# One more expert's down-projection in three f32r passes, and GpSimd's gate sum ahead of its x_decay

**Profile.** The page is one execution under the profiler, slowest core; times in us unless marked ns, Lnnn a source line. Parts: engine busy times, 40 slices in busy tenths (PEclk is TensorE's granted clock), DMA queues, the critical chain, the costliest instruction groups (busy, mean ns, idle before and its releaser), DMA issues.

```text
span 225.3 us, 3064 instructions
## 1 busy us (share of the span) xinstructions
PE 216.5 (96%) x890; PEld 143.1 (64%) x890; DVE 190.4 (85%) x454; ACT 171.5 (76%) x291; POOL 53.5 (24%) x48
## 2 busy tenths in 40 slices
PE   8899999999989999999999999999999979999993
PEld 8585465474746666676656766677656736675562
DVE  3797979989989998989989898989989798984574
ACT  2896986947699687996889787996789728934771
POOL 0002045222440226220550226220550125000010
PEclk9999999999999999999999999999999999999998
DMA  6990073003600255002920146003720247003901
GB/s 188 330 307 8 12 263 139 1 3 119 265 0 1 76 181 206 0 0 87 288 90 0 64 137 258 3 1 89 282 90 3 63 118 280 0 4 94 338 36 57
DMA packets 10129, 25.25 MB, mean 112 GB/s; under 512 B 1408, under 2 KB 3456, under 8 KB 9984
## 3 DMA queue, kind: packets, MB, share of 16 engines
q1 hardware_dynamic: 9680, 24.78, 32.4%
q10 hardware_dynamic: 432, 0.27, 0.4%
HBM read 22.42 MB, written 2.62 MB: 111 GB/s over the span
## 4 chain that ended last, share of the span: by engine, by line
DVE 30%; DMA 19%; PE 19%; ACT 18%; issue 10%; POOL 2%; SPq 1%; DVEq 0%; POOLq 0%; ACTq 0%
DMA gates<-gate_dram 12%; DMA gate_dram<-gate_T 7%; DVE h_shared L694 6%; ACT L278 5%; ACT gated_hi L373 5%; DVE x L602 4%; PE bank L1088 4%; PE bank L939 3%; ACT bank L360 3%; DVE h_gated L704 2%; PE bank L933 2%; ACT silu L349 2%; POOL x_decay L486 2%; PE bank L934 1%; PE bank L935 1%
## 5 line engine op out<-in xcount | busy, mean ns | idle before, releaser
L933 PE MATMUL bank<-x_hi,w_hi 128*128 128x512 f32 x105 | 55.4, 527 | 0.4 <-DVE w_lo L803 0.2
L278 ACT ACT_TABLE_LOAD x39 | 50.0, 1283 | 1.4 <-PEq L1220 0.7
L704 DVE TENSOR_TENSOR h_gated<-bank,gates 128x512 f32<-128x512 f32 x56 | 37.3, 682 | 7.8 <-DMA gates<-gate_dram 5.2
L360 ACT ACTIVATE bank<-bank 128x512 f32<-128x512 f32 x56 | 32.4, 581 | 12.2 <-PE bank L935 11.3
L935 PE MATMUL bank<-x_lo,w_hi 128*128 128x512 f32 x105 | 41.4, 394 | 0.0
L934 PE MATMUL bank<-x_hi,w_lo 128*128 128x512 f32 x105 | 41.4, 394 | 0.0
L1088 PE MATMUL bank<-h_gated,w_down 128*128 128x512 f32 x72 | 35.5, 594 | 0.4 <-DVE h_gated L704 0.4
L1042 PE MATMUL bank<-h_shared,w_down 128*128 128x512 f32 x64 | 30.3, 595 | 1.2 <-DVE h_shared L694 1.2
L933 PEld LDWEIGHTS bank<-x_hi,w_hi 128*128 128x128 f32 x105 | 19.7, 188 | 14.6 <-issue 8.7
L934 PEld LDWEIGHTS bank<-x_hi,w_lo 128*128 128x128 f32 x105 | 19.8, 189 | 10.3 <-issue 7.7
L694 DVE SCALAR_TENSOR_TENSOR h_shared<-silu,bank 128x512 f32<-128x512 f32 x32 | 21.7, 679 | 3.0 <-ACT silu L349 2.6
(11 more groups left out here) (158 smaller groups left out, 386.7 us busy)
## 6 DMA issues: line engine op xcount, KB each, us to landing
gates<-gate_dram SPq DMA_DIRECT2D x32, 512.0 KB, 5.4
out_T<-out_sb SPq DMA_DIRECT2D x7, 256.0 KB, 2.0
x_all<-in_xT SPq DMA_DIRECT2D x1, 1280.0 KB, 10.3
u_in<-in_uD SPq DMA_DIRECT2D x8, 128.0 KB, 3.1
x_all<-in_xT SPq DMA_DIRECT2D x3, 256.0 KB, 4.4
w_raw<-in_r1T SPq DMA_DIRECT2D x1, 512.0 KB, 6.7
w_down<-in_r2T SPq DMA_DIRECT2D x1, 512.0 KB, 8.3
gate_dram<-gate_T SPq DMA_DIRECT2D x8, 64.0 KB
```

Of the source, the lines that this page charges most:

```text
L278: nc.scalar.preload_act_table_set(name)
L360: nc.scalar.activation(UP[e][:], UP[e][:], ACT.Gelu).then_inc(gelu_ready, 1)
L704: tt(h_gated[k % NH][:], UP[e][:], gates[g % 2][:, e * N:(e + 1) * N], ALU.mult).then_inc(h_gated_ready, 1)
L933: nc.tensor.matmul(out, w_hi[:, w, :], hi, start=True, stop=False)
```

**Timings so far.**

| | before |
|---|---|
| time, median of 3 (lowest to highest) | 227.41 us (226.8 to 228.1) |
| the profiled execution: time, span | 227.04 us, 225.3 us |
| TensorE busy | 216.5 us (96%) |
| VectorE busy | 190.4 us (85%) |
| ScalarE busy | 171.5 us (76%) |
| GpSimd busy | 53.5 us (24%) |
| TensorE and VectorE busy in the 27 us from 121 to 148 | 26.90 us, 24.57 us |
| start of x1 of groups 3, 4 and 5 on VectorE | 86.40, 111.88, 137.21 us |
| x1 sum on VectorE: shortest, median, longest of 7 | 682, 1610, 1679 ns |
| starts of split downs on TensorE, one after the other | 215.50, 216.19, 216.89 us |
| two f32 downs on TensorE, and what follows them | start 218.57 us, next start 220.28 us |
| VectorE's wait for silu ahead of h_shared at 99.67 | 0.50 us |
| TensorE's wait for x2 ahead of linear at 99.22 | 0.15 us |

**Reference program.**

```python
# layer 0: gated recurrence
forget_norm = forget_gate / (forget_gate + input_gate + EPS)
new_info = input_norm * candidate
hidden = jnp.cumsum(scaling * new_info, axis=1) + jnp.exp(log_cumprod) * initial_hidden[:, None, :]
x = x + hidden
# layer 1: two shared experts, eight routed experts, two of them chosen per token
for e in range(N_SHARED):
    h = jax.nn.silu(x_flat @ s_w1[e].T) * (x_flat @ s_w3[e].T)
    shared_out = shared_out + h @ s_w2[e].T
...
for e in range(N_EXPERTS):
    h = jax.nn.gelu(x_flat @ r_w1[e].T, approximate=False)
    routed_out = routed_out + h @ r_w2[e].T * gates_full[:, e:e + 1]
x = x + (shared_out / N_SHARED + routed_out) / (N_SHARED + TOP_K)
# layer 2: a linear layer with a low-rank part per sequence and gelu; layer 3: a mask; both added to x
```

**Modification.** Expert 6 joins the experts whose down-projection runs as three f32r matmuls, from group 1 on. Its gated_hi copy goes to ScalarE behind the gelu of expert 7, its gated_lo subtraction to VectorE behind the gated tile of expert 7. GpSimd sums the gates of group g+2 before it makes x_decay of group g+1, no longer after. Two tiles that only the first group uses take the memory of x2 and x3.

```diff
--- before.py
+++ after.py
@@ -17,7 +17,7 @@
 NH = 6
 HALF = N // 2
 KEPT = 128
-MIDDLE = (2, 3, 4, 5)
+MIDDLE = (2, 3, 4, 5, 6)
 NM = len(MIDDLE)
 APART = 4
 
@@ -92,8 +92,6 @@
         forget_norm = sb("forget_norm", [128, N])
         inp_cand = sb("inp_cand", [128, N])
         new_info = sb("new_info", [128, N])
-        scaling = sb("scaling", [128, N])
-        retained = sb("retained", [128, N])
         rate = sb("rate", [128, GB * PAD])
         carry = sb("carry", [128, GB * PAD])
         pad_one = sb("pad_one", [128, GB * PAD])
@@ -130,6 +128,7 @@
         u_in = [sb(f"u_in{p}", [GB * R, N]) for p in range(2)]
         w_eff = [sb(f"w_eff{p}", [128, N]) for p in range(2)]
         x3 = sb("x3", [128, N])
+        scaling, retained = x2, x3
         x2_gain = hidden
         out_sb = sb("out_sb", [128, N])
 
@@ -510,9 +509,9 @@
             for g in range(GROUPS - 1):
                 new_infos(g + 1)
                 scale(g + 1)
-                add_x(g + 1)
                 if g + 2 < GROUPS:
                     gate_total(g + 2)
+                add_x(g + 1)
                 split_x1(g + 1)
                 if g >= 1:
                     first_low(g)
@@ -900,6 +899,7 @@
                 gated_low(g, 2)
                 gated_low(g, 3)
                 expert(g, 7)
+                gated_low(g, 4)
 
             first_step()
             for g in range(1, GROUPS):
```

**After the run.** Slower: a run takes 1.6% more time than it did.

With the change the kernel takes 231.14 us (median of 4 runs, 229.91 to 231.43) against 227.5 us before: a ratio of 1.0157, 95% interval 1.0124 to 1.0191. It is slower, by 3.6 us.

A forecast was written before the change was run, and what follows sets the result against it. The prediction took the loop of x1, ScalarE, VectorE and the gates' DMA as the bound. Six turns of about 0.6 us, 3.6 us less a few tenths, on 227.5 us gave 230.7 us, range 227.0 to 232.0.

The forecast's parts named there:

- the loop over x1, ScalarE, VectorE and the gates' DMA: In steady groups, x1, ScalarE's chain, VectorE's gate chain, the gates' DMA and first experts set the time; TensorE nearly full.
- copy and subtraction lie side by side: ScalarE's copy (about 0.52 us) and VectorE's subtraction (about 0.6 us) together lengthen each of six turns by 0.5 to 0.6 us.
- the moved gate sum takes from the decay scan what it gives to x1: GpSimd's sum pushes decay, scaled_cum and x_decay back about 1.1 us, spending the 0.93 us that x1 gains.
- the 0.1 us a turn that the prediction put on top: Net loss per turn from moving GpSimd's gate sum ahead of x_decay: +0.1 us.
- six turns of 0.6 us: Whole loss over the steady groups: six turns of about 0.6 us, 3.6 us, less a few tenths.
- the time behind the last x1 stays: In the tail nothing is gained, as the last low part makes TensorE wait there.

**Why the prediction was right, and where its sum was off.**

The main cause: to save TensorE 0.16 us a group, the change adds one copy to ScalarE and one subtraction to VectorE, and both additions lengthen the loop that sets the steady turn. The turn, from the end of one group's x1 to the end of the next, grows from 25.4 to 25.96 us.

- **That the turn is set by the loop over x1, ScalarE, VectorE and the gates' DMA, and not by TensorE's work: right.** With expert 6 in three passes but neither copy nor subtraction made for it, the turn stayed at 25.4 us and the kernel took 226.82 us; the weight load of linear only waited longer for x2, 0.32 us instead of 0.17.
- **That copy and subtraction lie side by side and add 0.5 to 0.6 us a turn together: right, but one of the two ways was missing.** With the copy alone a turn took 25.91 us, with the subtraction alone 26.0 us, with both 25.96 us. Each is enough, and taking away one of them gives nothing back in the turn. The prediction named only one way for the subtraction, ahead of the scores and x2. The trace of the kernel with the subtraction alone showed another that counts: x2 0.60 us late, TensorE waiting 0.49 us at linear, its gate products late, VectorE's inp_cand waiting 0.45 us for them, and the decay scan 0.60 us late. TensorE, 96% busy, does not set the turn by its own work here, but it passes the delay of x2 on whole.
- **That the moved gate sum takes from the decay scan what it gives to x1: right, without the 0.1 us a turn that the prediction put on top.** The scan went from 1.23 to 2.19 us, x1 from 1.68 to 0.69. With the sum moved and nothing else the kernel took 226.86 us, a ratio of 0.9992 with an interval from 0.9963 to 1.0021, and turns of 25.39 and 25.40 us. The Trainium skill, in "SBUF — State Buffer", section "Who interferes with whom", says that a VectorE instruction with two SBUF inputs contends with a GpSimd instruction that reads SBUF, and that the one that comes second waits. The traces agree: both the scan and the x1 sum have two inputs in SBUF, while two h_gated, which have one input in PSUM, took 1.25 us together (113.55 to 114.80) beside GpSimd's x_decay (113.79 to 114.98); one alone takes 0.68 us.
- **That this makes 3.6 us: the size of that term was off, and the measured 3.6 us holds something else.** The prediction counted six turns of 0.6 us. The trace has four of them, 0.54, 0.58, 0.55 and 0.54 us. The first of the six is only 0.29 us longer: there the sum fell beside the small copy of carry (0.83 us instead of 0.16) and held the scan no longer, so that x1's gain was not all spent; with the sum moved and nothing else this turn was 0.28 us shorter than before. The last of the six, into the last group, added nothing (22.07 us from the end of the last x1 to the first gated tile, against 22.13). The turn ahead of the six, whose downs are not split yet, added 0.21 us, which the prediction put at nothing; VectorE's one-time split of the weights, 1.44 us instead of 1.31 with the fifth expert, stands in that turn. With 0.14 us more behind the last x1 all this is 2.85 us. The other 1.25 us of the difference between the two profiles come from the start, ahead of all that was changed: TensorE's clock fell to 1.2 GHz there, and a stretch that took 2.19 us before took 3.88, in an execution that was 0.41 us ahead until then. Three of four runs with the change had a low mean clock (0.992 or 0.993), but only a quarter of those of the kernel before. That the change brings it on is not shown: of 32 runs of kernels with five split downs 10 had a mean clock under 0.995, of 42 with four also 10. The one run with the change that had 0.997 took 229.91 us, 2.7 us more than the 227.2 us that the kernel before takes at such a clock. So the change itself costs nearer to 2.8 than 3.6 us, with few runs behind that figure. That the forecast of 230.7 us and the median of 231.14 us lie so close is in part chance.
- **That the time behind the last x1 stays, as TensorE waits there for the last low part: right.** It was 36.75 us against 36.61, and TensorE waited 0.57 us for that low part. In the two kernels that made no subtraction for expert 6, one with two passes and one with three, it was 35.89 and 35.92 us; how much of that is TensorE's shorter work is not shown.

**What to carry to other kernels.**

Where several engines are all over 75% busy, ask for each added instruction which loop it joins, not which engine has the most work: here 0.16 us taken from the busiest engine cost 0.55 us a turn on two others. When two additions run side by side, neither undo by itself shows a gain; test them together as well. And before work is moved into an idle gap of GpSimd, look at what VectorE does in that gap.

**What the runs showed of the hardware.**

How small a VectorE instruction can be and still be held for most of a GpSimd instruction was not expected. The timeline of VectorE after, beside gate sums that GpSimd started at 56.47 and 83.98:

```profile
56.58 1.25 DVE L816 TENSOR_TENSOR hit_b<-all_zero,hit_a 128x32 f32<-128x32 f32 x1
...
84.44 0.83 DVE L537 COPY carry<-small 128x4 f32<-128x4 f32 x1
```

Before, the same two took 0.18 and 0.16 us. The copy has one input only, of 4 elements a partition; it too waited until the sum was at its end (83.98 + 1.26 = 85.24 us, the copy's end 85.27). The trace of before has one such case: carry at 183.32 took 0.79 us and ended at 184.11, where GpSimd's product scaled ended at 184.08.
